# Slot sums with tokens on partitions, and weight splits spread over attention steps, in an MoE, attention, MoE kernel

## The diff under test

The operands of the slot sums are exchanged: marks are stationary, 128 tokens at a time, and y is moving, so that tokens come out on partitions. PSUM is first filled with x by products with the identity (`take_tokens`), and the results are copied to x (layer 0) or to a stage from which they are stored (layer 1). Layer 0's loop covers 512 tokens, layer 1's 768; a late loop takes 512 more at a time. `gate`, `hidden` and `hiddenT` have one buffer in place of two, and the ring of gathered slots has 6 places in place of 8. The splits of the attention weights, in a new order, are partly done in the first projections and in steps 1 to 5 of the first block, and the moments in steps 6 to 8; the first low split and the statistics of odd tiles move into or behind layer 0's slot loop.

```diff
+WIDE, NARROW = 64, 32
+RANGE = B * WIDE
+FIRST = (RANGE, RANGE + B * NARROW)
...
# TensorE
-                for low in range(2):
-                    for kd in range(KD):
-                        last = mm(bank[4 + kd][:], y_parts[:, s, low, kd * P:kd * P + P], onehot[:, s % MARKS, :],
-                                  start=s == low == 0, stop=s == GROUPS - 1 and low == 1, skip_group_check=True)
-                last.then_inc(summed, 1)
+                final = s == GROUPS - 1
+                marks = onehot[:, s % MARKS, :]
+                for n in range(2):
+                    for low in range(2):
+                        last = sum_wide(bank[6:8], n, marks, y_parts[:, s, low, :], False, final and low == 1)
+                    if final:
+                        last.then_inc(bank_summed, 1)
+                if layer == 1:
+                    for low in range(2):
+                        for four in range(2):
+                            last = mm(bank[5][:, D * four:D * four + D], marks[:, RANGE + P * four:RANGE + P * four + P],
+                                      y_parts[:, s, low, :], start=False, stop=final and low == 1, skip_group_check=True)
+                    if final:
+                        last.then_inc(bank_summed, 1)
+                if not final:
+                    last.then_inc(summed, 1)
+
+            def sum_wide(banks, n, marks, parts, start, stop):
+
+                for pair in range(2):
+                    c = (2 * n + pair) * P
+                    last = mm(banks[n][:, D * pair:D * pair + D], marks[:, c:c + P], parts, start=start and pair == 0, stop=stop,
+                              skip_group_check=True)
+                return last
+
+            def take_tokens(layer):
+
+                for b in range(B):
+                    mm(wide_sums(bank[6:8], b), ident[:, 0:WIDE], x[:, 2 * b, :], start=b % 4 < 2, stop=False,
+                       skip_group_check=True, tile_position=(0, WIDE * (b % 2)))
+                if layer == 1:
+                    for b in range(B):
+                        mm(narrow_sums(b), ident[:, WIDE:WIDE + NARROW], x[:, 2 * b, :], start=b < 4, stop=False,
+                           skip_group_check=True, tile_position=(0, NARROW * (b % 4)))
...
+                take_tokens(layer)
                 pe.wait_ge(first_ready, keys_seen.add())
...
-                each_chunk(nc.tensor, most, sum_chunk)
-
-                pe.wait_ge(sumT_ready, 2 * (layer + 1))
...
-                with nc.tensor.If(most >= T // 2):
-                    back(1, late_raw[layer])
-                back(0, sums_raw)
+                with nc.tensor.If(most >= FIRST[layer]):
+                    with nc.tensor.Fori(1, RANGES) as r:
...
# VectorE
+                    if layer == 0 and 4 <= s < 12:
+                        spread([2 * (s - 4) + 1])
...
+                if layer == 0:
+                    split_low(0)
+                    dve.wait_ge(bank_summed, 1)
+                    for odd in range(2):
+                        nc.vector.tensor_copy(x[0:WIDE, 2 * odd, :], bank[6][WIDE * odd:WIDE * odd + WIDE, 0:D]).then_inc(x_final, 1)
+                else:
+                    dve.wait_ge(bank_summed, 2 + 2)
+                    nc.vector.tensor_copy(stage[:, 1, :], bank[7][:]).then_inc(staged[1], 1)
...
+            between.insert(1, lambda: split_low(3))
+            between.insert(5, lambda: split_low(4))
+            late_moments = moment_steps(4, TILES)
+            in_step = {n: [lambda n=n: split_low(n + 4)] for n in range(1, 6)}
+            in_step.update({6: late_moments[:6], 7: late_moments[6:12], 8: late_moments[12:]})
...
# ScalarE
+                if layer == 1:
+                    act.wait_ge(bank_summed, 2 + 1)
+                    nc.scalar.copy(stage[:, 0, :], bank[6][:]).then_inc(staged[0], 1)
+                    act.wait_ge(bank_summed, 2 + 3)
+                    nc.scalar.copy(stage[:, 2, :], bank[5][:]).then_inc(staged[2], 1)
...
             act.wait_ge(small_loaded, 80)
             expert_layer(0)
-            for n in range(len(splits)):
+            for n in range(2):
                 split_high(n)
+            act.wait_ge(bank_summed, 2)
+            for odd in range(2):
+                nc.scalar.copy(rows_of_bank(1, odd), bank[7][WIDE * odd:WIDE * odd + WIDE, :].rearrange(
+                    "p (b d) -> p b d", b=2)).then_inc(last_x_final, 1)
+            split_high(2)
...
+                    if i == 0 and n + 5 < len(splits):
+                        split_high(n + 5)
                     step(n)
...
# the queue of stores
+            for n in range(2):
+                sp.wait_ge(staged[n], 1)
+                for odd in range(2):
+                    sp.dma_start(result[0, 0:WIDE, 4 * n + odd:4 * n + odd + 3:2, :],
+                                 stage[WIDE * odd:WIDE * odd + WIDE, n, :].rearrange("p (b d) -> p b d", b=2)).then_inc(out_stored, 16)
+            sp.wait_ge(staged[2], 1)
+            for j in range(4):
+                sp.dma_start(result[0, WIDE:rows, j:B:4, :],
+                             stage[NARROW * j:NARROW * j + NARROW, 2, :].rearrange("p (b d) -> p b d", b=2)).then_inc(out_stored, 16)
```

More of the change, by code:

```diff
@@ L24 @@
 WORK_PER_BLOCK = KV * (G + 1) + KD + STEPS + 4 + 2
-CHUNK = 256
-RING = 8
+RING = 6
 IN_FLIGHT = 5
-CHUNKS = T // CHUNK
-FIRST = 2 * CHUNK
+WIDE, NARROW = 64, 32
+RANGE = B * WIDE
+FIRST = (RANGE, RANGE + B * NARROW)
+RANGES = T // RANGE
 MARKS = 4
-PG = FIRST // CHUNK
-PARTS = GROUPS // PG
 class Tally:
@@ L156, in macaron_kernel @@
                 slot_keys = sb(router, "slot_keys", [E, C])
+            with ExitStack() as lent:
+                sb(lent, "place_of_home_s_and_slots_", [P, UP + DOWN + RING * ROW])
+                stage = sb(lent, "stage", [P, 3, 2 * D])
             experts = ExitStack()
@@ L159, in macaron_kernel @@
                 sb(experts, "place_of_home_s_and_slots", [P, UP + DOWN + RING * ROW])
-                onehot = sb(experts, "onehot", [P, MARKS, FIRST], f32r)
+                onehot = sb(experts, "onehot", [P, MARKS, FIRST[1]], f32r)
                 slotsT = sb(experts, "slotsT", [P, 2, KD, P])
-                gate = sb(experts, "gate", [P, 2, F])
-                hidden = sb(experts, "hidden", [P, 2, F])
-                hiddenT = sb(experts, "hiddenT", [F, 2, P])
+                gate = sb(experts, "gate", [P, F])
+                hidden = sb(experts, "hidden", [P, F])
+                hiddenT = sb(experts, "hiddenT", [F, P])
                 weight4 = sb(experts, "weight4", [P, 2, EG])
@@ L178, in macaron_kernel, with wide_sums, narrow_sums @@
         bank = [ctx.enter_context(nc.psum_tensor(f"bank{n}", [P, 512], f32)) for n in range(8)]
-        sums_ps = [[bank[4], bank[6], bank[7], bank[3]], [bank[0], bank[1], bank[2], bank[5]]]
+        def wide_sums(banks, b):
+            return banks[b // 4][WIDE * (b % 2):WIDE * (b % 2) + WIDE, D * (b // 2 % 2):D * (b // 2 % 2) + D]
+        def narrow_sums(b):
+            return bank[5][NARROW * (b % 4):NARROW * (b % 4) + NARROW, D * (b // 4):D * (b // 4) + D]
         scores_ps, probsT_ps, work_ps, out_ps = bank[0:2], bank[2:4], bank[4:6], bank[6:8]
@@ L234, in macaron_kernel @@
         down_free = sem("down_free")
[L236 to L241, removed]
+        bank_summed = sem("bank_summed")
+        late_marked = [sem(f"late_marked{n}") for n in range(2)]
+        late_summed = [sem(f"late_summed{n}") for n in range(2)]
+        late_added = [sem(f"late_added{n}") for n in range(2)]
+        late_link = [sem(f"late_link{n}") for n in range(2)]
         last_token_ready = sem("last_token_ready")
@@ L244, in macaron_kernel @@
         limit_ready = sem("limit_ready")
-        sums_raw = sem("sums_raw")
-        late_raw = [sem(f"late_raw{n}") for n in range(2)]
-        late_final = [sem(f"late_final{n}") for n in range(2)]
         x_final = sem("x_final")
+        last_x_final = sem("last_x_final")
+        staged = [sem(f"staged{n}") for n in range(3)]
         out_stored = sem("out_stored")
@@ L272, in macaron_kernel @@
         AHEAD = GROUPS - 4
-        done_with_s = [homes_[:AHEAD].index(homes_s[0]) + 1 for homes_ in layer_homes]
         done_with_q = layer_homes[0].index(homes_q[-1]) + 1
@@ L295, in macaron_kernel, with rows_of_bank @@
                   (wv_loaded, wv_raw[:], [w[:] for w in wv], 1.0)]
-        splits += [(wq_loaded, heads_of(wq_raw, kv), [heads_of(w, kv) for w in wq], SCALE) for kv in range(1, KV)]
-        splits += [(wo_loaded, rows_of(wo_raw, kv), [rows_of(w, kv) for w in wo], 1.0) for kv in range(KV)]
-        Q_SPLIT, O_SPLIT = [2, 4, 5, 6], [7, 8, 9, 10]
+        q_splits = [(wq_loaded, heads_of(wq_raw, kv), [heads_of(w, kv) for w in wq], SCALE) for kv in range(KV)]
+        o_splits = [(wo_loaded, rows_of(wo_raw, kv), [rows_of(w, kv) for w in wo], 1.0) for kv in range(KV)]
+        splits += [q_splits[1], o_splits[0], q_splits[2], o_splits[1], q_splits[3], o_splits[2], o_splits[3]]
```

(157 more changed lines are left out.)

14 lines of the change are left out of this document (4 added, 10 removed).

## What the kernel has to compute

```python
# B=8, S=256, D=256 (2048 tokens); 16 heads of 128 in 4 groups; E=64 experts, K=8 per token, F=96, C=32 slots each
x = x + 0.5 * ffn(layernorm(x))       # layer 0
x = x + attention(layernorm(x))
x = x + 0.5 * ffn(layernorm(x))       # layer 1

def moe(x, router_w, w1, v1, w2):     # tokens ordered t = s * B + b
    probs = softmax(x @ router_w.T); wts, idx = top_k(probs, 8); wts /= sum(wts)
    # the first C=32 tokens (in the order of t) that chose an expert fill its slots; the others are dropped
    h = silu(einsum('ecd,efd->ecf', xg, w1)) * einsum('ecd,efd->ecf', xg, v1)
    y = einsum('ecf,efd->ecd', h, w2)
    return zeros((T, D)).at[tok].add(y[e, pos] * where(valid, w, 0))
```

## Baseline

| | |
|---|---|
| median of 3 runs | 735.38 us (731.9 to 735.87) |
| the profiled execution: its own time, span | 736.92 us, 735.1 us |
| PE, PEld, DVE, ACT busy | 627.3, 522.7, 526.3, 373.4 us |
| mean granted TensorE clock | 0.94 of full speed |
| 58 to 106 us (slot loop, layer 0) | PE 44.71 us busy of 48, clock 0.92 |
| 118 to 152 us (first projections, step 0) | PE 22.75, DVE 27.90 us busy of 34, clock 0.80 |
| 152 to 160 us | PE 7.95 us busy of 8, clock 0.61 |
| 720 to 735.1 us (end of layer 1) | PE 8.64, DVE 4.73 us busy of 15.1 |

### One profiled run, no edit

How to read it: one execution, slowest core, us unless ns; L and a number is a source line. 1 busy time by engine, 2 the same in 40 slices (tenths; PEclk the granted TensorE clock), 3 DMA queues, 4 the chain that set the end, 5 groups by cost and what they waited for, 6 DMA issues and landing times.

```text
span 735.1 us, 11752 instructions
## 1 busy us (share of the span) xinstructions
PE 627.3 (85%) x4354; PEld 522.7 (71%) x4354; DVE 526.3 (72%) x1322; ACT 373.4 (51%) x1001; POOL 57.8 (8%) x56
## 2 busy tenths in 40 slices
PE   3606985879999999999999999999999996726986
PEld 2303645669998988999897999898899985413655
DVE  6763547887778768788777777876877777683544
ACT  1402446436566655665665566565566663322430
POOL 3124310000000000000000000000000000034310
PEclk9957996989999999999999999999999999866999
DMA  9994950000000000000000000000000070975901
GB/s 336 421 361 162 350 199 1 1 0 2 1 1 1 1 1 1 1 1 1 1 1 0 1 1 1 1 2 1 1 1 2 1 282 11 408 286 152 336 10 58
DMA packets 27146, 62.46 MB, mean 85 GB/s; under 512 B 6800, under 2 KB 17168, under 8 KB 26832
## 3 DMA queue, kind: packets, MB, share of 16 engines
q1 hardware_dynamic: 25520, 56.45, 20.3%
q0 software_dynamic: 1568, 5.25, 2.3%
HBM read 54.34 MB, written 7.34 MB: 84 GB/s over the span
## 4 chain that ended last, share of the span: by engine, by line
PE 79%; DVE 11%; ACT 4%; issue 3%; DMA 1%; POOL 0%; ACTq 0%; DVEq 0%; SPq 0%
PE bank L1146 18%; PE bank L1148 18%; PE bank L1147 18%; PE bank L1198 7%; PE bank L997 4%; PE bank L1019 4%; PE bank L1062 3%; PE bank L1029 2%; PE bank L987 1%; DVE best L749 1%; PE bank L1102 1%; PE bank L1052 1%; DVE keys L751 1%; DVE ln L673 1%; DMA slots<-token_table,slot_index 1%
## 5 line engine op out<-in xcount | busy, mean ns | idle before, releaser
L592 ACT ACTIVATE probs<-bank,negmax 128x256 f32<-128x256 f32 x256 | 121.4, 493 | 0.6 <-DVE negmax L888 0.6
L605 ACT CAST probsT_hi<-bank 128x512 fp32r<-128x512 f32 x128 | 68.9, 590 | 86.1 <-PE bank L1198 86.1
L888 DVE TENSOR_REDUCE negmax<-bank 128x2 f32<-128x512 f32 x128 | 81.9, 681 | 0.5 <-PE bank L1148 0.5
L926 DVE TENSOR_TENSOR probsT_lo<-bank,probsT_hi 128x512 fp32r<-128x512 f32 x128 | 81.8, 681 | 0.4 <-ACT probsT_hi L605 0.4
L575 ACT ACTIVATE o_hi<-bank,bv 128x512 fp32r<-128x512 f32 x64 | 44.2, 690 | 65.6 <-PE bank L1148 65.6
L1146 PE MATMUL bank<-k_hi,q_hi 128*128 128x256 f32 x256 | 72.8, 284 | 2.9 <-issue 2.9
L874 DVE SCALAR_TENSOR_TENSOR o_lo<-bank,bv,o_hi 128x512 fp32r<-128x512 f32 x64 | 48.0, 750 | 37.5 <-ACT o_hi L575 37.5
L896 DVE TENSOR_SCALAR probs<-probs,rowinv 128x256 f32<-128x256 f32 x256 | 73.1, 349 | 2.3
L1146 PE MATMUL bank<-o_hi,wo_hi 128*128 128x256 f32 x256 | 73.1, 286 | 1.6 <-DVE o_lo L874 1.6
L1148 PE MATMUL bank<-k_hi,q_lo 128*128 128x256 f32 x256 | 72.8, 284 | 0.0
L1147 PE MATMUL bank<-k_lo,q_hi 128*128 128x256 f32 x256 | 72.7, 284 | 0.0
(11 more groups left out here) (161 smaller groups left out, 1325.2 us busy)
## 6 DMA issues: line engine op xcount, KB each, us to landing
up_r<-up_in SPq DMA_DIRECT2D x12, 768.0 KB
up_q<-up_in SPq DMA_DIRECT2D x12, 768.0 KB
down_r<-down_in SPq DMA_DIRECT2D x11, 512.0 KB
down_q<-down_in SPq DMA_DIRECT2D x11, 512.0 KB
up_o<-up_in SPq DMA_DIRECT2D x6, 768.0 KB, 17.2
token_table<-xn SPq DMA_DIRECT2D x16, 256.0 KB, 9.2
down_o<-down_in SPq DMA_DIRECT2D x6, 512.0 KB, 18.1
x<-x_in SPq DMA_DIRECT2D x4, 512.0 KB, 5.4
```

Source lines behind the costliest of these rows:

```text
L592: nc.scalar.activation(probs[:, n % 2, t, :], scores_ps[head][:, qt * S:qt * S + S], ACT.Exp, bias=negmax[:, n % 2, t:t + 1], accum_out=ro ...
L605: nc.scalar.copy(probsT[0][:, head].rearrange("p c s -> p (c s)"), probsT_ps[head][:]).then_inc(probsT_high, 1)
L888: nc.vector.reduce_max(negmax[:, n % 2, 2 * head:2 * head + 2], scores_ps[head][:].rearrange("p (t s) -> p t s", t=2), AX.X, negate=True). ...
L926: nc.vector.tensor_tensor(probsT[1][:, head].rearrange("p c s -> p (c s)"), probsT_ps[head][:], probsT[0][:, head].rearrange("p c s -> p ( ...
```

## A guess before measuring

TensorE was taken as never without work in the slot loop, but idle during VectorE's weight splits. Terms 1.5 - 3 - 5 - 5 - 2 = -13.5 us, less 1 us in hand, -12.5: 723 us, range 716 to 730.

## Measured

The kernel now needs 2.5% less time.

| | before | after |
|---|---|---|
| median, us | 735.32 (731.9 to 735.87, 4 runs) | 716.18 (715.25 to 717.61, 4 runs) |
| ratio | | 0.975, 95% interval 0.973 to 0.9769 |
| the profiled execution: its own time, span | 736.92, 735.1 us | 716.03, 714.2 us |
| PE, PEld, DVE, ACT busy, us | 627.3, 522.7, 526.3, 373.4 | 622.6, 525.1, 517.9, 373.9 |

The kernel became 19.1 us faster; 12.4 were forecast. The profiled executions lie 20.9 us apart by their spans, since the one of before was on the slow side of its runs. TensorE's busy time fell by only 4.7 us of that.

What follows compares the result with a forecast made beforehand.

Steps and rivals of the forecast that it cites:

- the three places of the gain: Layer 1's end (net 3 us), behind layer 0 (about 5 us), weight splits before attention's steps (5 us, 2 more from TensorE's clock).
- 1 us kept in hand: Taken off the forecast gain of 13.5 us for waits at the single-buffered gate and hidden, leaving 12.5.
- 0.13 us for a 256-wide sum product: Slot loops: price taken between 0.12 and 0.146 us; 1.5 us lost in layer 0, about 10 in layer 1.
- Layer 1's end, 13 us saved: Behind layer 1's sums: of 19.9 us some 7 remain (copy, eight store issues, landing); 13 saved, net 3.
- About 5 us behind layer 0: Between layer 0's sums and first projection: transposes back (3.3 us), an add and the first low split (1.14 us) go.
- The pause around the splits: TensorE stands still from 143.0 to 151.0 during VectorE's splits; spread over steps they cost some 3 us, 5 saved.
- The clock: Around the weight splits: TensorE's clock need not fall there, 2 us more saved.
- The other side of the forecast: Products at 0.146 us or more (+3.8, +13 us), eight attention steps each delayed over 1.5 us: about 738 us; slower 0.02.

## Looking back

### Why the prediction was right, and where it was too low

The forecast was 723 us, a gain of 12.4; measured were 716.18, a gain of 19.1. The direction was right, and so were the three places of the gain. The price of a sum product and the cost of the spread splits were too high, the idle time to be won back from the splits was too long, and 1 us kept in hand for waits at the single-buffered `gate` and `hidden` was not needed: TensorE was busy for all of 37.0 us of layer 1's loop (661.2 to 698.2).

- **The main cause.** No single part of the change makes the gain: three places on the path of TensorE do. With the weight splits and moments alone put back where they were, the changed kernel took 725.85 us: the spread is worth 9.7 of the 19.1 us there. With layer 1's loop alone widened to 768 tokens, the kernel before took 729.91 us against 734.42, 4.5 us by the medians and 4 to 8 by the interval. The rest, some 5 us (1 to 6 by that interval), was not run alone. What the traces show for it is the end of layer 0: without copy and transposes behind the sums, x was complete 5.6 us sooner (107.0 against 112.6 us), 1.6 of which were there already at the end of the sums.

- **0.13 us for a 256-wide sum product, taken from between 0.12 and 0.146: this step failed.** It cost 0.118 us with marks stationary as with y stationary. The 0.146 was the mean of a chunk that ran in part at half clock: the first 16 products took 3.25 us at a granted clock of 0.50 to 0.73, the last 32 took 3.75 us at 1.00. The forecast should have cut that row by clock. By the Trainium skill, page "TensorE: Matmul & The Clock Gate", section "Wait — 56ns, not 53.3ns?", products issued back to back start N / 2.4 GHz + 2.5 ns apart at the full clock, an estimate of 109 ns for 256 columns; the trace has 118, close to that and far from 146. At 0.118 us a product, layer 1's loop grew by 0.49 us a step (3.11 against 2.62), 7.8 over 16 steps, where 10 were forecast; the stretch around it grew by 6.1. Layer 0's loop took 2.65 us a step, as before, and its sums ended 1.6 us sooner instead of 1.5 later; the earlier end is no merit of the change, since a kernel with the old sums and only the splits spread had it too (105.5 us against 107.5).

- **Layer 1's end, 13 us saved: right, 12.5 measured.** What bought it is the width of the loop, not the orientation. The old orientation with a loop of 768 ends 7.7 us behind its sums, with transposes and adds; the new one 7.4 us behind, as eight small stores now issue one after another, in 5.9 us where 4.3 had been forecast. With the new orientation and a loop of 512, the late pass came back and the kernel took 728.29 us, 12.1 more.

- **About 5 us behind layer 0: right, 4.3 measured, but a second queue stood close by.** The forecast named the transposes, the add and one low split. In the kernel before, ScalarE's ten high parts and its table load stood ahead of the high part of xT, which began at 119.67, while VectorE's low splits held back the low part until 120.65. Had x alone come sooner, ScalarE's queue would have been the next bound. With only its high parts put back in one run, the first projection of the changed kernel came at 119.49 us instead of 117.25, and the kernel took 719.32 us, 3.1 more. The page "ScalarE: Activation LUTs" of the Trainium skill, section "What ACT_TABLE_LOAD costs", gives 1283 ns for such a load; the trace has 1.28 us. The load is there before and after; in the changed kernel it runs at 108.09, and ScalarE then waits 3.6 us for the products that transpose x.

- **The pause around the splits, 8 us long, 3 us of it to be paid back in the steps: both sizes were wrong, and they cancelled.** The forecast had TensorE stand still while VectorE worked off splits, from 143.0 to 151.0 us. TensorE had products until 147.05 and was idle for 5.0 us. And the spread splits cost nothing that shows, where 3 us had been put down: VectorE's work in steps 1 to 8 rose from 44.9 to 50.8 us of 56.3, TensorE was busy throughout in both kernels, and the kernel after stayed 13.3 us ahead, step for step. So 4.9 us came back in idle time where 8 less 3 were forecast; that the two agree is luck. The clock gave 2.5 us, 2 forecast, and the stretch from the first projection to step 1 fell by 7.4 (36.2 to 28.7), 7 forecast.

- **The parts are not independent.** The spread alone, on the kernel before, gave 5.3 us (729.1 against 734.35), and its undoing in the changed kernel cost 9.7. Before, x came so late that ScalarE was nearly ready for it in any case; once x comes early, high parts in one run hold it back by over 2 us.

- **The other side of the forecast,** a slower kernel of about 738 us, had products of 0.146 us or more and delays of over 1.5 us a step. Neither came: 0.118 us, and no delay.

- **What is left open.** 1.6 us up to the end of layer 0's sums, 1.2 us between attention and layer 1's first gather, and some 1.2 us at the start of layer 1's loop. From step 1 to that gather all other kernels took 505.0 to 505.5 us, those with the same sums among them, and the changed one 504.1. From the gather to the first sums that run regularly it was 12.3 us before, 11.1 after and 11.6 to 11.8 in the others. So no part of the change is credited with them.

### What to carry to other kernels

Cut a row that serves as a price by the granted clock before the mean of it is used: one pause ahead of a short run of products made a good price look 25% too dear. Whether an engine stands still while another works is read from its own rows, not from the other's: the chain showed 8 us of splits, and TensorE was idle for 5 of them. Housekeeping for later stages goes into steps where its engine has waits, in small pieces, and it is checked on every engine's own queue: a second engine's run of the same housekeeping was the next bound as soon as the first was cleared. Where a loop is followed by a rare extra pass, ask of the data how often that pass runs; widening the loop by 0.49 us a step (7.8 us in all) bought back 12.5 us of tail. For data whose last held token lies below 512 the wide loop would only cost; no run here has such data.

### What the runs showed of the hardware that was not expected

- Exchanging stationary and moving operand left the price as it was: eight products of 128 by 256 took 0.94 us, like the four of 512 columns that they replace, though twice as many weight loads stand between them (PE's weight loads 1.00 us of 1.21 for the eight).
- A pause is no sure sign of a slow clock. After 2.06 us without work, with the clock still at 1.00, the chunk of the kernel before fell to 0.50; after 1.64 us, the late pass of the changed kernel with a loop of 512 tokens ran all 128 products at 1.00. The runs do not show what decides between the two.
- Eight small stores from the stage took 2.71 and 3.24 us to issue, four at a time, 0.68 and 0.81 us each, while four stores of 256 KB took 2.17 us, 0.54 each. A store of 32 or 64 partitions was not cheaper to issue than one of all 128; they also differ in their pattern, and the runs do not separate the two.
